# Four first convolutions on alternating bank sets at the start of a two-convolution binary block, with GpSimd adding the bias of the first passed channels

**Trace summary.** The page is one execution under the profiler, slowest core; times in us unless marked ns, Lnnn a source line. Parts: engine busy times, 40 slices in busy tenths (PEclk is TensorE's granted clock), DMA queues, the critical chain, the costliest instruction groups (busy, mean ns, idle before and its releaser), DMA issues. The chain is left out here.

```text
span 506.2 us, 6970 instructions
## 1 busy us (share of the span) xinstructions
PE 457.1 (90%) x2616; PEld 253.6 (50%) x2616; DVE 453.3 (90%) x360; ACT 417.6 (83%) x227; POOL 137.5 (27%) x133
## 2 busy tenths in 40 slices
PE   5998989999999899999999999999999999899570
PEld 2554545555555455555555555555555555555230
DVE  4767999999999899999999999999999998998774
ACT  2686897979997978978999798878998799878774
POOL 0011222322333223223332232233332332333320
PEclk9999999999999999999999999999999999999796
DMA  8999998999999999999999999999999999999998
GB/s 304 423 418 429 411 395 334 374 431 416 426 395 434 419 428 412 396 427 405 425 416 426 423 408 425 398 429 411 431 414 428 422 406 423 406 378 398 425 425 346
DMA packets 24426, 206.83 MB, mean 409 GB/s; under 512 B 3296, under 2 KB 3296, under 8 KB 12512
## 3 DMA queue, kind: packets, MB, share of 16 engines
q1 hardware_dynamic: 12352, 103.95, 51.3%
q0 software_dynamic: 7168, 51.38, 24.2%
q10 hardware_dynamic: 4896, 51.38, 23.9%
HBM read 103.95 MB, written 102.76 MB: 408 GB/s over the span
## 5 line engine op out<-in xcount | busy, mean ns | idle before, releaser
L444 PE MATMUL conv<-packed,signs 128*128 128x392 f16 x2304 | 411.8, 334 | 29.6 <-DVE main L332 19.8
L444 PEld LDWEIGHTS conv<-packed,signs 128*128 128x128 f16 x2304 | 223.0, 98 | 208.0 <-issue 39.6
L605 POOL TENSOR_SCALAR main<-main,t 128x1568 f32<-128x1568 f32 x60 | 98.4, 1640 | 234.0 <-DVE packed L317 233.1
L514 ACT ACTIVATE low_conv<-conv 128x1568 f16<-128x1568 f32 x64 | 94.0, 1468 | 64.1 <-PE conv L444 63.5
L332 DVE SCALAR_TENSOR_TENSOR main<-conv,t,main 128x1568 f32<-128x1568 f32 x64 | 118.3, 1848 | 16.4 <-PE conv L454 16.4
L324 DVE SCALAR_TENSOR_TENSOR main<-low_conv,t,main 128x1568 f32<-128x1568 f16 x64 | 122.7, 1916 | 3.2 <-ACT low_conv L514 3.2
L552 ACT ACTIVATE high<-main,t 128x3136 f32<-128x3136 f32 x32 | 92.8, 2899 | 6.6 <-DVE main L339 6.6
L565 ACT ACTIVATE main<-main,t 128x3136 f32<-128x3136 f32 x30 | 87.0, 2900 | 0.0
L317 DVE TENSOR_TENSOR packed<-upper,lower 128x1680 f16<-128x1680 f16 x64 | 66.2, 1034 | 9.9 <-PE conv L444 2.9
L339 DVE TENSOR_SCALAR main<-main,t 128x3136 f32<-128x3136 f32 (+1 forms) x36 | 65.6, 1821 | 1.3
L454 PE MATMUL conv<-low_conv,unpack 128*128 128x392 f16 x256 | 52.8, 328 | 5.3 <-ACT low_conv L514 5.3
(11 more groups left out here) (43 smaller groups left out, 20.5 us busy)
## 6 DMA issues: line engine op xcount, KB each, us to landing
main<-x SPq DMA_DIRECT2D x31, 1568.0 KB, 14.6
out<-main ACTq DMA_DIRECT2D x30, 1568.0 KB, 11.7
pass<-x SPq DMA_DIRECT2D x32, 784.0 KB, 12.4
main<-x SPq DMA_DIRECT2D x32, 784.0 KB, 8.6
out<-high POOLq DMA_DIRECT2D x32, 784.0 KB, 8.6
out<-pass POOLq DMA_DIRECT2D x32, 784.0 KB, 12.5
out<-main ACTq DMA_DIRECT2D x4, 784.0 KB, 5.4
main<-w SPq DMA_DIRECT2D x2, 576.0 KB, 8.5
```

Source lines behind the costliest of these rows:

```text
L444: ins = nc.tensor.matmul(conv[b][:, chunk * BANK:chunk * BANK + CHUNK], signs[k][:, tap * P:(tap + 1) * P], window[:, :, 0:SIDE], start=(t ...
L514: nc.scalar.activation(chunk_view(low_conv[b][:, :]), bank_view(b), ACT.Copy, bias=0.0, scale=GRID / RADIX).then_inc(low_ready[k], 1)
L605: return nc.gpsimd.tensor_scalar(part, part, high[:, 1:2], low[:, 1:2], ALU.min, ALU.max)
```

**Starting point.**

| what | value |
|---|---|
| median of 3 runs (lowest, highest) | 510.49 us (510.23, 513.0) |
| the profiled execution: its time, its span | 507.97 us, 506.2 us |
| PE, DVE, ACT, POOL busy share of the span | 90%, 90%, 83%, 27% |
| DMA moved, mean rate | 206.83 MB, 409 GB/s |
| PE: 4 matmuls of `take_off` in the opening | 0.82 us |
| ACT: one half's signs (L524, L526), `low_conv` (L514), `high` (L552) | 1.64, 1.47, 2.90 us |
| DVE: `sum_up` (L332), `sum_low` (L324), clip of an image (L339) | 1.85, 1.84, 1.91 us |
| DVE: `packed` (L317), scaling of `lower` (L306) | 1.03, 0.58 us |

**Task.**

```python
P = 128
x_act, x_idle = x[:, :P], x[:, P:]
out = bn(conv3x3(sign(x_act), sign(w1)), bn1...)
out = clip(out + x_act, -1, 1)
x_idle = x_idle + move0_bias
out = channel_shuffle(concat([out, x_idle], axis=1))      # two groups
x_act2, x_idle2 = out[:, :P], out[:, P:]
out = bn(conv3x3(sign(x_act2), sign(w2)), bn2...)
out = clip(out + x_act2, -1, 1)
x_idle2 = x_idle2 + move1_bias
out = channel_shuffle(concat([out, x_idle2], axis=1))
```

**Change tried.** The first six convolutions (first ones of images 0 to 3, then second ones of images 0 and 1, then first of image 4) use the two sets of banks, `packed` and `low_conv` in turn, whichever kind they are (`OPENING`). PE takes the lower half of a convolution off inside the next one, after 2 or 4 taps of it. The zero matmuls between the first convolutions are gone. DVE and ACT get a written-out order for these steps; from step 4 the kernel runs as before. The biases of passed channels 0 to 3 are added by GpSimd in place of ScalarE, each after a `sum_low`.

```diff
+OPENING = ((0, 0), (0, 1), (0, 2), (0, 3), (1, 0), (1, 1), (0, 4))
 def buffers(k, n):
+    if isinstance(n, int) and (k, n) in OPENING:
+        at = OPENING.index((k, n))
+        return at % 2, *((OPENING[at - 2][0], OPENING[at - 2][1] + 1) if at >= 2 else (0, 0))
     if k == 1 and isinstance(n, int) and n == IMAGES - 2:
-        return 0, IMAGES
+        return 0, 0, IMAGES
     if k == 1 and is_last(n):
-        return 1, IMAGES - 2
-    return k, n
+        return 1, 1, IMAGES - 2
+    return k, k, n
...
-PASS_HEAD_ADDS = {1: (0, 1), 2: (2, 3), 3: (4, 5)}
+PASS_HEAD_ADDS = {3: (4, 5)}
...
+                b, by, users = buffers(k, n)
                 dve.wait_ge(upper_ready[k], n + 1)
                 dve.wait_ge(lower_ready[k], n + 1)
                 if reused:
-                    dve.wait_ge(conv_ready[b], users)
+                    dve.wait_ge(conv_ready[by], users)
...
+            scale_lower(1)
+            pack(0, 1, reused=False)
             take_signs(1)
-            for it, c in steps(dve.Fori, MAIN_SLOTS, head=4, turns=3):
+            def take_second(it, c, reused=True):
+                n = image(it, c)
+                slot, turn = main_slot(it, c)
+                dve.wait_ge(mix_in[slot], turn * 16 + 16)
+                dve.wait_ge(clipped[0], n + 1)
+                take_upper(1, main[slot], thresh, n, reused)
+                take_lower(1, main[slot], thresh, n, reused)
+                pack(1, n)
+            def clip_first(it, c):
+                n = image(it, c)
+                clip(0, main[main_slot(it, c)[0]][:, :], (low_summed, n), (up_summed, n))
+            sum_low(0, main[0], 0)
+            sum_up(0, main[0], 0)
+            scale_lower(2)
+            pack(0, 2)
+            clip_first(0, 0)
+            sum_low(0, main[1], 1)
+            sum_up(0, main[1], 1)
+            clip_first(0, 1)
+            scale_lower(3)
+            pack(0, 3)
+            sum_low(0, main[2], 2)
+            sum_up(0, main[2], 2)
+            take_second(0, 0, reused=False)
+            clip_first(0, 2)
+            sum_low(0, main[3], 3)
+            sum_up(0, main[3], 3)
+            take_second(0, 1)
+            scale_lower(4)
+            pack(0, 4)
+            sum_low(1, main[0], 0)
+            sum_up(1, main[0], 0)
+            for it, c in steps(dve.Fori, MAIN_SLOTS, head=4, turns=3, skip=4):
...
-            for it, c in steps(pe.Fori, 1, head=3, turns=IMAGES - 3):
+            for n in range(4):
+                pe.wait_ge(packed_ready[0], n + 1)
+                if n >= 2:
+                    pe.wait_ge(up_summed[0], n - 1)
+                taps(0, n, 0, 2)
+                if n >= 1:
+                    take_off(0, n - 1)
+                taps(0, n, 2, TAPS - 2).then_inc(conv_ready[0], 1)
+            pe.wait_ge(s_signs[1], 1)
+            for n in range(2):
+                pe.wait_ge(packed_ready[1], n + 1)
+                pe.wait_ge(up_summed[0], n + 3)
+                taps(1, n, 0, 4)
+                if n == 0:
+                    take_off(0, 3)
+                else:
+                    take_off(1, 0)
+                taps(1, n, 4, TAPS - 4).then_inc(conv_ready[1], 1)
+            for it, c in steps(pe.Fori, 1, head=5, turns=IMAGES - 5, skip=4):
                 now, before, last = (image(it, c - d, 1) for d in (0, 2, 3))
                 if now is not None:
+                    by, users = buffers(0, now)[1:]
                     pe.wait_ge(packed_ready[0], now + 1)
-                    if not isinstance(now, int) or now > 0:
-                        pe.wait_ge(up_summed[0], now)
+                    pe.wait_ge(up_summed[by], users)
...
-                if before is None and now is not None:
-                    keep_busy(WARM_GAP)
...
+            take_signs(0, 1)
+            round_low(0, 0, reused=False)
+            take_signs(0, 2)
+            act_engine.wait_ge(s_params, 1)
+            round_low(0, 1, reused=False)
+            move(0, 0)
+            take_signs(0, 3)
+            round_low(0, 2, reused=True)
+            move(0, 1)
+            take_signs(0, 4)
+            round_low(0, 3, reused=True)
+            move(0, 2)
+            round_low(1, 0, reused=True)
+            add_pass(0, 3)
+            round_low(1, 1, reused=True)
+            for it, c in steps(act_engine.Fori, MAIN_SLOTS, head=4, turns=3, skip=4):
...
+                if c == 4:
+                    act_engine.wait_ge(low_summed[1], 1)
+                    act_engine.wait_ge(up_ready[1], 1)
+                if now is not None:
+                    round_low(0, now, reused=True)
+                add_pass(it, c)
...
+            for n in range(PASS_AT_START):
+                pool.wait_ge(low_summed[0], n + 1)
+                pool.wait_ge(pass_in[n], 16)
+                nc.gpsimd.tensor_scalar(pass_tile[n][:, :], pass_tile[n][:, :], pass_add, None,
+                                        ALU.add).then_inc(pass_added_first, 1)
+                pool.wait_ge(pass_added_first, n + 1)
+                store_pass(n, n)
+                if n >= 1:
+                    pool.wait_ge(moved, n)
+                    store_high(n - 1, (n - 1) % HIGH_SLOTS)
+            clip_lower(0)
+            store_pass_added(3)
+            for c in range(4, IMAGES + 2):
```

More of the change, by code:

```diff
@@ L42, with steps @@
 WARM_UP = 24
-WARM_GAP = 8
 GAMMA, BETA, MEAN, VAR, MOVE0, MOVE1, PASS0, PASS1 = 0, 2, 4, 6, 8, 9, 10, 11
 PARAMS = 12
-def steps(fori, unroll, head, turns, count=IMAGES + 3):
-    for c in range(head):
+def steps(fori, unroll, head, turns, count=IMAGES + 3, skip=0):
+    for c in range(skip, head):
         yield 0, c
@@ L201, in binary_block @@
         pass_added = sem("pass_added")
+        pass_added_first = sem("pass_added_first")
         out_final = sem("out_final")
@@ L309, in pack @@
             def pack(k, n, reused=True):
-                b, users = buffers(k, n)
+                b, by, users = buffers(k, n)
                 dve.wait_ge(upper_ready[k], n + 1)
@@ L396, in _ @@
             dve.wait_ge(s_params, 1)
+            scale_lower(1)
+            pack(0, 1, reused=False)
             take_signs(1)
-            for it, c in steps(dve.Fori, MAIN_SLOTS, head=4, turns=3):
+            def take_second(it, c, reused=True):
[31 more added lines that the diff above has]
+            for it, c in steps(dve.Fori, MAIN_SLOTS, head=4, turns=3, skip=4):
                 now, leaving, before, last, ahead = (image(it, c + d) for d in (0, -1, -2, -3, 1))
                 if leaving is not None:
-                    clip(0, main[main_slot(it, c - 1)[0]][:, :], (low_summed, leaving), (up_summed, leaving))
+                    clip_first(it, c - 1)
                 if before is not None:
[L407 to L412, removed]
+                    take_second(it, c - 2)
                 if last is not None:
@@ L481, in _ @@
                     taps(0, now, 5, TAPS - 5).then_inc(conv_ready[0], 1)
-                if before is None and now is not None:
-                    keep_busy(WARM_GAP)
-                if isinstance(before, int) and before == 0:
-                    pe.wait_ge(s_signs[1], 1)
                 if before is not None:
+                    by, users = buffers(1, before)[1:]
                     pe.wait_ge(packed_ready[1], before + 1)
-                    if last is not None:
-                        b, users = buffers(1, before)
-                        pe.wait_ge(up_summed[b], users)
+                    pe.wait_ge(up_summed[by], users)
                     taps(1, before, 0, 4)
@@ L508, in round_low @@
                 act_engine.wait_ge(conv_ready[k], n + 1)
-                b, users = buffers(k, n)
+                b, by, users = buffers(k, n)
                 if reused:
-                    act_engine.wait_ge(low_summed[b], users)
-                    act_engine.wait_ge(up_ready[b], users)
+                    act_engine.wait_ge(low_summed[by], users)
+                    act_engine.wait_ge(up_ready[by], users)
                 nc.scalar.activation(chunk_view(low_conv[b][:, :]), bank_view(b), ACT.Copy, bias=0.0,
@@ L538, in _, with move, add_pass @@
                                  bias=tiny, scale=LARGE).then_inc(upper_ready[0], 1)
[L539 to L555, removed]
+            def move(it, c):
+                n = image(it, c)
+                slot, turn = high_slot(it, c)
+                if not isinstance(n, int) or n >= HIGH_SLOTS:
+                    act_engine.wait_ge(high_out[slot], turn * 16)
+                act_engine.wait_ge(clipped[0], n + 1)
+                nc.scalar.activation(high_tile[slot][:, :], main[main_slot(it, c)[0]][:, :], ACT.Identity,
+                                     bias=high_add).then_inc(moved, 1)
+            def add_pass(it, c):
                 for n, slot, turn in passes(it, c, PASS_HEAD_ADDS, PASS_ADDS, PASS_LAST_ADDS):
@@ L559, in _ @@
                                          bias=pass_add).then_inc(pass_added, 1)
+            take_signs(0, 1)
```

(31 more changed lines are left out.)

**After the run.** Run time went up by 0.63%.

The changed kernel is slower. Its median is 513.02 us (21 runs), against 510.18 us for the kernel before (21 runs). The ratio is 1.0063, 95% interval 1.0043 to 1.0082, so between 2.2 and 4.2 us were lost. Forecast were 507.0 us and a gain of 3.5. The profiled execution took 513.52 us, with a span of 511.7 us.

What follows compares the result with a forecast made beforehand. The prediction took a dependence chain between first convolutions on the same banks to bound the opening. A gain of 4.5 us there less 1 us of extra mix waits gave 3.5 us off: 507.0 us, 80% range 503.0 to 511.0.

Steps and rivals of the forecast that it cites:

- What bounds the opening: Opening: a 6.31 us first convolution starts only every 10.8 us, behind round, take-off and upper sum; other banks fill the gap.
- The sum for the opening: Start of image 4's first convolution: 54.6 us without PE waits, plus about 2.4 and 2, about 59.2; before 63.7.
- The way to slower: Opening: GpSimd's four adds each meet a lower sum (5.4 us), first mix loads 1.5 us late: 513 us; slower chance 0.11.
- The mix loads: Opening: second convolutions of images 0 and 1 wait for packing on VectorE and mix loads, about 2 us together.
- The zero matmuls "lay in waits and count for nothing": Opening, on PE: the removed zero matmuls lay in waits, so removing them counts for nothing.
- A lead is carried to the end if DMA follows: After the opening: PE and VectorE are 96% and 95% busy, so the 4.5 us lead should last if DMA follows.
- The dip of DMA: At 80 to 100 us DMA runs at 345 GB/s against 416; earlier stores can fill this 3.4 us of slack.
- The extra 1 us of mix waits: Main part: VectorE, which already waited 4.8 us for mix loads, waits 1 us more.

**Why the prediction was wrong.**

**The main cause of the slowdown** is GpSimd's add. It takes 4.23 us where it was placed beside a 1.84 us sum, and holds up the VectorE operation that follows: 7.3 us in the four adds of the opening, of which 4.2 came back at the first convolution of image 4 when they were left out. With the adds left out the kernel took 508.32 us, 0.9998 of the kernel before (0.9968 to 1.0028), against 1.0063 (1.0043 to 1.0082) with them. With the same GpSimd slot filled by a 1.64 us operation it took 507.21 us, 0.9978 (0.9941 to 1.0016).

- **What bounds the opening.** The prediction said that a first convolution started only every 10.8 us because round, take-off and upper sum stood between two on the same banks, and that the other banks remove this. Right: without the adds the convolutions of images 0 to 2 follow each other within 0.3 us.
- **The sum for the opening.** It put the first convolution of image 4 at 59.2 us, 4.5 us earlier than before. It came at 69.8 us (the start of this convolution is called the mark below). This is the step that failed. The sum itself adds up to 59.0 (54.6 + 2.4 + 2), and it left out the adds, had too little for the mix loads (next point) and nothing for the clock (the point after). It had no term for the adds at all, and they are what made the kernel slower than before. The way to slower did name GpSimd, with 5.4 us, but on the wrong operation: it took a lower sum beside a GpSimd operation (3.18 us in place of 1.84) as the model. The new adds start when the lower sum is over, spare the upper sum out of PSUM, and hit what comes next. The length that counted was that of an add, and no row of the kernel before had one on GpSimd; the 1.64 us of its clip on the same shape was no guide. That this way to slower came to 513 us and the median was 513.02 is luck: it was built from a gain of 4.5 us that did not come, 5.4 us at the wrong operation, and 1.5 us for mix loads that the changed kernel's opening did not wait for.
- **The mix loads.** The prediction allowed about 2 us for packing and mix loads together. In the changed kernel the adds hid the matter. With the adds left out and zero matmuls put back, the second mix load took 14.9 us to land, VectorE waited 4.36 us for it and TensorE 4.74, and the mark was at 65.7 us, no lead at all. The stores of passed channels, issued earlier in the new opening, shared a full DMA with that load. With those four stores issued later and nothing else moved in the order, the mark came to 59.9 us and the time to 505.73 us, 0.9880 of the kernel before (0.9828 to 0.9933). So the 59.2 us were within reach, but only with the stores out of the way and without the adds.
- **The zero matmuls "lay in waits and count for nothing".** Wrong in the opening, small in the end. Without them the granted clock fell to 0.83 on average in 30 to 50 us, where it had been 1.00, and 16 matmuls after a 3.86 us wait took 4.55 us in place of 2.91. With 8 of them put back in each of three waits and 8 more at the start, adds kept, the clock was still low after two of these waits; the mark moved by 1.8 us, all of it by the first convolution, and the time to 1.0048 (1.0015 to 1.0080), not resolved from 1.0063. That first convolution is slow in some executions whatever the change: its 44 matmuls took 9.31 us in another run with the same 32 zero matmuls ahead of it. (The Trainium skill, TensorE: Matmul & The Clock Gate, section What's actually happening, says that a monitor sets the clock by how busy the engine has been, to full or half. The rows of the changed kernel agree: 0.50 in 31 to 34 us, behind a wait of 2.2 us, and 1.00 in 37 to 40 us.)
- **A lead is carried to the end if DMA follows.** Open. From the mark to the end the profiled executions took 442.5 us before and 441.9 after, so a delay of 6.1 us is passed on almost whole (5.5). A lead is another matter. With the late stores the median was 4.8 us under the kernel before (510.57 - 505.73), but the profiled execution, 3.8 us ahead at the mark, was only 1.0 us ahead at the end: it lost 4 us between 77 and 88 us, with TensorE waiting 2.89 us and then at low clock, and 4.76 us in a wait for the last mix load. The dip of DMA was the slack as forecast, though it lay at 70 to 80 us in the changed kernel (268 GB/s); with late stores that stretch ran at 408 GB/s, and a smaller dip opened at 30 to 40 us (311 GB/s). The extra 1 us of mix waits was too low for this case: 8.6 us in place of 4.8 in the one profile.
- **Not separated.** The share of the late stores in the gain was tested with the adds left out only; how the new opening would do with the adds back on ScalarE and late stores was not tried, so a gain for a kernel that computes the right output is not shown. What took the lead at 83 us is open. Issuing loads one step later made the kernel slower (1.0125 with the new opening, 1.0174 with the old one), with waits of 13.6 and 17.1 us of ScalarE for passed channels beside it.

**What to carry to other kernels.**

Before an operation is moved to GpSimd "beside" another engine's, take its duration there for exactly that form, and compare it with the window it must fit: here the sum beside it, which reads PSUM, was spared, and the next SBUF operation of VectorE paid what hung over. When a faster opening issues stores earlier on a full DMA, look for the next small load that a chain waits for; with the adds left out, delaying four stores that nobody waited for turned a rearrangement worth nothing into one worth 1.2% in the median of four runs. Delaying loads is another thing: an engine with a fixed order stops at the first tile that is missing.

**What the runs showed of the hardware.**

- GpSimd's one-operation add of a per-partition scalar on 128x1568 fp32 took 4.22 to 4.23 us in all four places, its two-operation clip (min, max) on the same tiles 1.64 us.
- A VectorE operation that waits for GpSimd counts as busy: 0.58 us of work shows as 3.17. A longer mean of a group with unchanged work is the sign to look for (656 against 577 ns for the scaling).
- A 784 KB load needed 8.6 us in the median. The second mix load, with 2.4 MB of loads issued 6 us ahead of it on its queue, needed 14.9 us with the stores of passed channels beside it and less than 10.3 us (39.49 to 49.79) with these stores moved behind it.
- TensorE came back at 1.2 GHz from each of its waits of 2.2 to 3.9 us in the opening of the changed kernel. In the kernel before it kept full clock after waits of 2.70 and 1.85 us. With 8 zero matmuls at the start of a wait of some 4 or 6 us the clock was low all the same (4.55 us for the next 16), in a wait of some 2 us it stayed full (1.53 us for the next 8).
